# Weight-layout DMAs over all chunks of a cross attention, and a weight split one block later on GpSimd

### What is the reference?

```python
x = x + _L1_xattn_ref(_layernorm(x), ctx_4096, ...)   # kv = concat([context, latents]); k = rms_norm(kv @ Wk); v = kv @ Wv
x = x + _L1_attn_ref(_layernorm(x), ...)              # selective scan:
    # state = exp(delta * A) * state + (delta * u) * B ; y = sum(state * C) + u * D ; (y * silu(gate)) @ W_out.T
x = x + _L1_ffn_ref(_layernorm(x), ...)               # octonion linear layers with ternary weights:
    # Wq = scale * clip(round(W / scale), -1, 1);  M = einsum('jik,jod->koid', S_OCT, Wq)   (S_OCT: signs 0, 1, -1)
    # h = silu(gate) * up with M_gate, M_up; then M_down
```

### What does the change do?

SyncE's instructions of the second cross attention are written out for all 8 batches instead of two batches and a loop. From the third chunk load to the last, each is followed by one thirtieth of the 192 copies (6 or 7); before, each of the third and fourth chunks of the first two batches was followed by a quarter (48). In the scan, GpSimd's split of weight block k moves from the end of block k to the end of block k+1.

```diff
@@ load_chunk (second cross attention, SyncE)
                 sp.dma_start(ct_raw[:, t % 2], ctxT_dram[n]).then_inc(ct_in[t % 2], 16)
+                if spread and n >= 2:
+                    spread(sp, n - 2, B * CHUNKS - 2)
@@ run
-                fill = spread if isinstance(pair, int) and pair == 0 else None
...
                 for t in range(2, CHUNKS):
                     load_chunk(pair, par, t)
-                    if fill:
-                        fill(sp, par * 2 + t - 2, 4)
-
-            over_batches(sp, run)
+
+            if spread:
+                for b in range(B):
+                    run(b // 2, b % 2)
+            else:
+                over_batches(sp, run)
@@ stage_scan, GpSimd
+            def weight_lo(k):
+                pool.wait_ge(w_hi_done, k + 1)
+                pool.tensor_tensor(w_lo[:, k, :], w_raw[:, k % 2], w_hi[:, k, :].bitcast(F32),
+                                   ALU.subtract).then_inc(w_lo_done, 1)
...
-                pool.wait_ge(w_hi_done, k + 1)
-                pool.tensor_tensor(w_lo[:, k, :], w_raw[:, k % 2], w_hi[:, k, :].bitcast(F32),
-                                   ALU.subtract).then_inc(w_lo_done, 1)
+                if k:
+                    weight_lo(k - 1)
                 if k >= 2:
                     make_lo(k - 2)
+            weight_lo(MC - 1)
             make_lo(MC - 2)
             make_lo(MC - 1)
```

### What does the profiler show before the change?

How to read it: one execution, slowest core, us unless ns; L and a number is a source line. 1 busy time by engine, 2 the same in 40 slices (tenths; PEclk the granted TensorE clock), 3 DMA queues, 4 the chain that set the end, 5 groups by cost and what they waited for, 6 DMA issues and landing times. The chain is left out here.

```text
span 1810.6 us, 23700 instructions
## 1 busy us (share of the span) xinstructions
PE 1584.3 (87%) x8286; PEld 1309.5 (72%) x8286; DVE 945.7 (52%) x1619; ACT 731.2 (40%) x1419; POOL 628.8 (35%) x605
## 2 busy tenths in 40 slices
PE   6799999999999688788976999999999998855577
PEld 5578888888888566666755888888888876743457
DVE  5525555555555665547213444444444455668972
ACT  5434444444444353445313333343433344444422
POOL 4524434444344200116213333333333430126741
PEclk9999999999999998889998999999999999868998
DMA  7410101110120361546334211011010206442002
GB/s 272 147 34 18 42 9 45 41 41 12 41 87 0 97 215 72 186 163 208 112 74 92 66 53 41 12 46 35 23 46 6 87 12 206 143 164 83 18 0 74
DMA packets 99933, 141.41 MB, mean 78 GB/s; under 512 B 20513, under 2 KB 64705, under 8 KB 95761
## 3 DMA queue, kind: packets, MB, share of 16 engines
q1 hardware_dynamic: 99856, 140.43, 24.2%
HBM read 118.88 MB, written 29.88 MB: 82 GB/s over the span
## 5 line engine op out<-in xcount | busy, mean ns | idle before, releaser
L67 PE MATMUL x_c_kp<-x_w_hi,x_ct_hi 128*128 128x512 f32 x512 | 210.4, 411 | 11.9 <-POOL x_ct_lo L754 8.5
L67 PE MATMUL x_c_vp<-x_w_hi,x_ct_hi 128*128 128x512 f32 x512 | 212.9, 416 | 1.5 <-ACT x_c_vv L611 1.5
L760 POOL TENSOR_TENSOR x_c_krr<-x_c_kms,minus_half 128x4 f32<-128x4 f32 x128 | 128.9, 1007 | 226.3 <-DVE x_c_kms L669 226.0
L69 PE MATMUL x_c_kp<-x_w_hi,x_ct_lo 128*128 128x512 f32 x512 | 201.7, 394 | 0.0
L69 PE MATMUL x_c_vp<-x_w_hi,x_ct_lo 128*128 128x512 f32 x512 | 201.2, 393 | 0.0
L68 PE MATMUL x_c_vp<-x_w_lo,x_ct_hi 128*128 128x512 f32 x512 | 201.1, 393 | 0.0
L68 PE MATMUL x_c_kp<-x_w_lo,x_ct_hi 128*128 128x512 f32 x512 | 200.9, 392 | 0.0
L754 POOL TENSOR_TENSOR x_ct_lo<-x_ct_raw,x_ct_hi 128x512 fp32r<-128x512 f32 x62 | 79.4, 1281 | 339.2 <-ACT x_ct_hi L597 339.2
L611 ACT ACTIVATE x_c_vv<-x_c_vp 128x512 f32<-128x512 f32 x128 | 76.5, 598 | 297.5 <-PE x_c_vp L69 297.5
L602 ACT ACTIVATE x_c_ksq<-x_c_kp 128x512 f32<-128x512 f32 x128 | 76.6, 598 | 207.7 <-PE x_c_kp L69 206.1
L765 POOL TENSOR_TENSOR x_c_k_lo<-x_c_kT,x_c_k_hi 128x512 fp32r<-128x512 f32 x114 | 146.8, 1287 | 0.0
(11 more groups left out here) (303 smaller groups left out, 3564.5 us busy)
## 6 DMA issues: line engine op xcount, KB each, us to landing
x_ct_raw<-ctxT SPq DMA_DIRECT2D x64, 256.0 KB, 3.3
x_o_raw<-wo SPq DMA_DIRECT2D x64, 256.0 KB, 5.9
x_q_raw<-wq SPq DMA_DIRECT2D x14, 1024.0 KB, 6.5
x_q_raw<-wkv SPq DMA_DIRECT2D x8, 1024.0 KB, 5.5
q_scratch<-x_ocur SPq DMA_DIRECT2D x32, 256.0 KB, 2.3
x_c_qcur<-q_scratch SPq DMA_DIRECT2D x16, 512.0 KB, 4.1
o_scratch<-x_ocur SPq DMA_DIRECT2D x16, 512.0 KB, 3.0
x_o_oraw<-o_scratch SPq DMA_DIRECT2D x32, 256.0 KB, 3.6
```

The costliest lines, as they stand in the source:

```text
L67: pe.matmul(out, a_hi, b_hi, start=first, stop=False)
L69: return pe.matmul(out, a_lo, b_hi, start=False, stop=last)
L760: pool.tensor_tensor(krr[:, j, :], kms[:, j, :], c.minus_half[:, 0:GRP], ALU.pow).then_inc(krr_done, 1)
```

### What were the times without the change?

| | |
|---|---|
| median of the runs | 1816.34 us |
| profiled execution, its span | 1812.34 us, 1810.6 us |
| busy PE, DVE, ACT, POOL | 1584.3, 945.7, 731.2, 628.8 us |
| issue of one copy of the gate and up weights (128 of them, 895.7 to 983.1 us) | 469 / 592 / 844 ns, min / median / max |
| issue of one copy of the down weights (64, 983.7 to 1031.5 us) | 693 / 694 / 1333 ns |
| context chunk, issue to landing | 3.3 us median |
| first scan of the second block on VectorE | starts at 1642.02 us |
| second group of exponentials of that block on ScalarE | starts at 1639.82 us |
| loads of the laid-out gate and up weights | issued at 1614.6 and 1615.2 us |

### Did it help?

Faster: a run takes 1.7% less time than it did.

The kernel after takes 1785.3 us, the median of four runs (1782.15 to 1786.32), against 1816.43 us before, the median of four. The ratio is 0.9826, 95% interval 0.9809 to 0.9843. That is 31.1 us less where 29.8 us were forecast, and inside the range.

The account below looks back on a forecast made before the run. The prediction took the first chunks of the second cross attention to be bound by data, not TensorE. Its sum was 1816.3 - 27.7 (late chunk loads) - 2.1 (scan) = 1786.5 us, range 1781 to 1796.

Parts of the forecast that it names:

- the first and largest step of the prediction: First chunks of the second cross attention: 48 copies delay the next chunk load about 28 us; 27.7 us come back.
- No new stall: Second cross attention: 6 or 7 copies take 4 to 5 us of a roughly 17 us slot, so no stall.
- strongest way to the other side: Third chunk of every batch pushed back: 5 us stall in seven batches, 35 us, ending at 1822 us; slower 0.02.
- The scan term: Scan: with the later split x is ready, VectorE starts at about 1639.8 instead of 1642.0; 2.1 us come back.

### Why was the prediction right, and where its terms were off?

**The main cause: two context chunks no longer come late behind bundles of 48 copies.** That the copies delay the loads, and that the time comes back, was the first and largest step of the prediction, and it held. SyncE issues in order; 48 copies take it 30.7 us, at the same 0.6 us each as in a bundle of 6 (3.8 us); the prediction said about 28 us, from the issue instructions without the gaps between them. Two such bundles stood ahead of the loads of the fourth and fifth chunk of the second cross attention, and ScalarE, which makes their high halves, waited 12.0 and 21.3 us. From the second to the ninth chunk the kernel took 148.2 us before and 119.7 us after. With the copies spread and the scan left alone it took 119.6 us there and 1786.5 us in all; with the bundles left and the scan changed, 148.0 us there and 1811.5 us in all.

**Two of the four bundles did the harm.** From the issue of the load ahead of a bundle until ScalarE came to the next chunk there were 22.2, 13.2, 43.7 and 44.2 us; the bundles took 30.7, 30.5, 32.4 and 36.0 us. The first two did not fit, and made a chunk late; the third and fourth fitted, and no chunk behind them was waited for.

**It is the issue time, not the traffic.** With the copies in eight bundles of 24 behind the third to tenth chunk loads, the last copy was issued as early as in the kernel before, DMA moved at least as many bytes per second in the same stretches (69 and 100 GB/s against 69 and 90), and the time was 1785.5 us. Nor was it SyncE's loop: with its instructions written out and the bundles of 48 kept, the kernel took 1812.7 us. The Trainium skill, "DMA: Bandwidth & Descriptors", section "Issuing engines are not separate DMA queues", says that the time a sequencer spends on initiating a DMA is usually small beside the DMA itself. The trace agrees for one copy of the gate and up weights, 0.64 us beside a median of 2.3 us from issue to landing; 48 in a row ahead of a load that is wanted are another matter.

**How a late chunk, wanted only a chunk later, stopped TensorE.** ScalarE makes the high half of chunk n+1 ahead of the squares of chunk n. While it waited, the squares waited too, and with them the keys' norms and TensorE's transposes. From TensorE's timeline of the kernel before, the two restarts, each with the next transposes, and matmuls behind the second restart:

```profile
933.26 1.12 PE L810 MATMUL x_c_ktp<-ident,x_c_khat 128*128 128x128 f32 x4 [8.40 <-DVE x_c_khat L674]
...
938.27 0.60 PE L810 MATMUL x_c_ktp<-ident,x_c_khat 128*128 128x128 f32 x4
...
964.75 1.12 PE L810 MATMUL x_c_ktp<-ident,x_c_khat 128*128 128x128 f32 x4 [17.71 <-DVE x_c_khat L674]
...
966.94 0.63 PE L67 MATMUL x_c_vp<-x_w_hi,x_ct_hi 128*128 128x512 f32 x1
...
968.25 0.40 PE L68 MATMUL x_c_vp<-x_w_lo,x_ct_hi 128*128 128x512 f32 x1
...
969.41 0.60 PE L810 MATMUL x_c_ktp<-ident,x_c_khat 128*128 128x128 f32 x4
```

The same transposes in the kernel after:

```profile
927.97 0.60 PE L813 MATMUL x_c_ktp<-ident,x_c_khat 128*128 128x128 f32 x4
...
931.70 0.60 PE L813 MATMUL x_c_ktp<-ident,x_c_khat 128*128 128x128 f32 x4
...
940.33 0.60 PE L813 MATMUL x_c_ktp<-ident,x_c_khat 128*128 128x128 f32 x4
...
944.05 0.60 PE L813 MATMUL x_c_ktp<-ident,x_c_khat 128*128 128x128 f32 x4
```

Each wait of ScalarE reached TensorE less 3.6 us (11.99 - 8.40 and 21.29 - 17.71). The two idle times are 26.1 of the 28.5 us. Nearly all of the other 2.4 us is the slow clock behind them. While TensorE idled the granted clock fell to its lower level, 1.2 GHz (0.53 from 930 to 933 us, 0.52 from 950 to 964.7 us); it stood at 0.50 until 937 and 967 us, and was full again by 938 and 968 us. At the low clock a matmul of 512 columns took 0.63 us instead of 0.40 us. From a restart to the next transposes it took 5.01 and 4.66 us, against 3.73 and 3.72 us in the trace after: 2.2 us lost. The Trainium skill, "PSUM — Partial Sum Buffer", section "Engine vs sequencer instructions", calls the queues of ScalarE, VectorE and GpSimd "strict FIFO"; the trace agrees, no square of a chunk was done in the 21.3 us in which ScalarE waited for the next chunk.

**The size of the gain.** The prediction set 27.7 us for this term, by giving the matmuls that ran in the 90 us from 900 to 990 us the pace of the first cross attention; the traces show 28.5 us. Counting matmuls took in idle time and slow clock together; the idle time of TensorE in these 90 us alone would have given 26.6 us. That the median, 1785.3 us, came within 1.2 us of the 1786.5 us forecast is in part luck: 19 runs of the kernel before lay between 1808.1 and 1822.8 us.

**No new stall.** The 6 or 7 copies behind a chunk load were to take 4 to 5 us of a slot of about 17 us and to stall nothing. They took 3.6 to 5.2 us; a slot is 17.9 us late in the stage, but 12.4 us in the first batch, which attends to nothing yet, still about three times the copies there. The prediction's strongest way to the other side, 5 us of stall at the third chunk of each later batch, did not come: ScalarE waited for no chunk, and from the ninth chunk to the last both traces take 399.5 us.

**The scan term was mis-sized, 2.1 us forecast and 1.4 us seen.** The step was that, with the split one block later, GpSimd's x would be ready and VectorE would start about when ScalarE's second group of exponentials does. That is what happened: the wait changed from GpSimd's x to ScalarE. The two starts that the term was taken from, 1642.0 and 1639.8 us, are 2.2 us apart, not 2.1. More to the point, the prediction held the arrival of the first weight block fixed, and it varies: ScalarE waited 7.2 us for it before and 8.0 us after. Over the six traces VectorE's wait is ScalarE's less 2.8 or 2.9 us with the old split (7.2 to 4.4, 6.9 to 4.0) and less 4.9 or 5.0 us with the new (8.0 to 3.0, 9.0 to 4.1, 8.5 to 3.5, 8.4 to 3.4). So the reordering is worth 2.1 us at equal arrival, and the later arrival took 0.7 us of them back. GpSimd's other 36 us of waits were off the path: in all six traces the time from the first scan to the last is 121.2 us plus this one wait of VectorE.

**What stays open.** The runs of one kernel differ by several microseconds, so the times cannot show the 1.4 us of the scan; only the traces do. With the scan change alone the median fell by 3.4 us, and the interval of its ratio, 0.9959 to 0.9994, leaves out 1 by little; its trace shows only 0.3 us of that in the scan, and where the rest comes from, if it is there, stays open. What a short wait of ScalarE costs in a batch without heads to attend was not measured.

### What carries over to other kernels?

Where one engine issues all DMAs in order, fit background copies to the slack of the next load: the number of copies between two loads times their issue time, against the time until that load is wanted; finer than that brought nothing here (1785.5 us with 24 copies per chunk, 1785.3 us with 6 or 7). An engine that prefetches for the next step in the same in-order stream as this step's work turns a late prefetch into a stall of this step, so its wait starts to cost before the data are multiplied: here TensorE stood idle for all but 3.6 us of each of the two long waits.

### What was not expected of the hardware?

With bundles of 24 copies ScalarE waited 12.6 us for chunks, five times and at most 4.9 us, and it cost 0.8 us, while the two waits of 12.0 and 21.3 us before cost 28.5 us: of each of the two long ones TensorE was spared the first 3.6 us only. The short ones fell where TensorE had heads to attend as well, so the two cases differ in more than length.

The same kind of copy, 42.5 KB from DRAM to DRAM, kept SyncE busy for different times: 0.59 us (median, without gaps) for the gate and up weights, whose copies move rows of 680 bytes, and 0.69 to 0.70 us for the down weights, written in rows of 256 bytes; a context chunk of 256 KB took 0.33 us. What sets it was not tried.
